# Attention contexts by eight 32x64 tiles of the array, query square sums by four 32-column tiles

## The diff under test

The context of a tile is taken as eight products of 32 rows by 64 columns: sequence `b` has its own 32 rows of the array and its own PSUM bank, the heads of either parity their own 64 columns. So the values lie once, in 64 columns, and not on a diagonal; the result lies as `oT` wants it, and one eviction replaces four. The banks hold one tile's results rather than two in turn. In layer 2 the square sums of four query chunks go to four strips of 32 columns, four products at a time, the roots of the key lengths come at query step 3 instead of 6, and the transpose of the first half's sums goes ahead of the keys' scaling. The zeroing of `vbd` falls away.

```diff
...
     if family(st) == "att":
         return dict(split=1, wq_hi=1, wq_split=1, q=16, q_sb=16, k=2, kk=1, v=1, v_sb=1, sc=8, biased=16, rowmax=8,
                     sub=8, ex=8, rsum=8, p=16,
-                    pt=8, pt_sb=8, pv=16, o=32, wo=2, zeroed=1, bm=16, sq=1, ssq=1, k_sb=1, q2=16,
-                     ss=16, ss_rows=2, rq=2)
+                    pt=8, pt_sb=8, pv=8, o=8, wo=2, zeroed=1, bm=16, sq=1, ssq=1, k_sb=1, q2=16,
+                     ss=4, ss_rows=2, rq=2)
     if family(st) == "self":
                     return dict(zeroed=1, qkv=5, q_sb=1, k_sb=1, v_sb=2, sc=8, sub=8, ex=8, rsum=8, p=8, pt=8, pt_sb=8, pv=8, c=8,
                     ct=8, ct_sb=8, wo=4)
...
         q2 = sb("q2", [P, 4 * TOK])
         kbd = sb("kbd", [P, BATCH * 2 * KEYS])
         vbd = sb("vbd", [P, TILES * 256])
+
+        values_of = vbd[:, 0:TILES * 64].rearrange("p (t d) -> p t d", d=64)
         oT = sb("oT", [P, 16 * 512])
         vself = oT[:, 8 * 512:16 * 512]
+        query_sums = oT[:, 7 * TOK:8 * TOK]
         bm = sb("bm", [P, TILES * 16 * KEYS])
         mask_u8 = sb("mask_u8", [P, 2 * TOK], U8)
         brow = sb("brow", [P, 2, 4, KEYS])
...
                 pool.tensor_tensor(w_lo[:, 0:TOK], att_w[:, 0:TOK], w_hi[:, 0:TOK], ALU.subtract)\
                     .then_inc(s["wq_split"], 1)
 
-                if layer == 2 and "att1" in stages:
-                    pool.memset(kbd[:, :], 0.0).then_inc(s["zeroed"], 1)
-                else:
-                    chain.step(pool.memset(vbd[:, :], 0.0))
-                    pool.memset(kbd[:, :], 0.0).then_inc(s["zeroed"], 1)
+                pool.memset(kbd[:, :], 0.0).then_inc(s["zeroed"], 1)
                 if layer == 1:
                     pool.wait_ge(c_mask, 16)
                     pool.wait_ge(c_brow, 16)
...
                                   start=True, stop=True)
                     last.then_inc(s["ssq"], 1)
 
-                def query_norm(k):
-
-                    half, g2, h4 = Q_ORDER[k]
-                    pe.wait_ge(*s.at("q2", k + 1))
-                    if k == 8:
+                def query_norms(n):
+
+                    pe.wait_ge(*s.at("q2", 4 * n + 4))
+                    if n == 2:
                         pe.wait_ge(*s.at("k_sb", 1))
-                    window = sm("headsel", HEADSEL - (SEQ * h4 + 2 * g2), P)
-                    mm(psum[:, (4, 7)[half], :], window, q2[:, (k % 4) * HALF:(k % 4 + 1) * HALF],
-                       start=k % 8 == 0, stop=k % 8 == 7).then_inc(s["ss"], 1)
+                    for k in range(4 * n, 4 * n + 4):
+                        half, g2, h4 = Q_ORDER[k]
+                        window = sm("headsel", HEADSEL - 2 * g2, SEQ)
+                        last = mm(psum[SEQ * h4:SEQ * h4 + SEQ, (4, 7)[half], :], window,
+                                  q2[:, (k % 8) * HALF:(k % 8 + 1) * HALF], start=g2 == 0, stop=g2 == 1)
+                    last.then_inc(s["ss"], 1)
 
 
                 for k, (half, g2, h4) in enumerate(Q_ORDER):
...
                     hs = slice(half * HALF, (half + 1) * HALF)
                     mm3(psum[:, Q_BANKS[k % 3], :], (w_hi[:, c * P:(c + 1) * P], w_lo[:, c * P:(c + 1) * P]),
                         (in_hi[:, hs], in_lo[:, hs]), True, True).then_inc(s["q"], 1)
-                    if layer == 2 and k == 4:
+                    if layer == 2 and k == 3:
                         key_norms()
-                    if layer == 2 and k >= 2:
-                        query_norm(k - 2)
+                    if layer == 2 and k >= 5 and k % 4 == 1:
+                        query_norms(k // 4 - 1)
                 if layer == 2:
-                    query_norm(14)
-                    query_norm(15)
+                    query_norms(3)
                 pe.wait_ge(*s.at("q_sb", 16))
                 pe.wait_ge(*s.at("kk", 1))
                 pe.wait_ge(*s.at("v_sb", 1))
...
                     last.then_inc(s["pt"], 1)
 
                 def contexts(t):
+
+
                     pe.wait_ge(*s.at("pt_sb", t + 1))
-                    if t >= 2:
-                        pe.wait_ge(*s.at("o", 4 * t - 4))
-                    for bp in range(2):
-                        v0 = t * 256 + bp * P
-                        mm(psum[:, 3 + 2 * (t % 2) + bp, :], vbd[:, v0:v0 + P], pT[:, t % 2, :], start=True, stop=True)\
-                            .then_inc(s["pv"], 1)
+                    if t >= 1:
+                        pe.wait_ge(*s.at("o", t))
+                    for b in range(4):
+                        r = slice(32 * b, 32 * b + 32)
+                        heads = pT[r, t % 2, :].rearrange("p (g q x) -> p q g x", g=2, q=2)
+                        for par in range(2):
+                            last = mm(psum[64 * par:64 * par + 64, 3 + b, 0:256], values_of[r, t, :],
+                                      heads[:, par, :, :], start=True, stop=True)
+                    last.then_inc(s["pv"], 1)
 
                 o = oT[:, :].rearrange("p (n c i) -> p c n i", c=8, i=SEQ)
 
...
                         pe.wait_ge(*s.at("biased", 2 * TILES))
                     if t >= 6:
                         project(0, ((0, 1, 2), (3, 4, 5), (6, 7))[t - 6])
-                pe.wait_ge(*s.at("o", 4 * TILES))
+                pe.wait_ge(*s.at("o", TILES))
                 project(1, range(8))
 
             def self_attention(st):
...
                 layer = int(st[3])
                 kv = kbd[:, :].rearrange("p (b q k) -> p b q k", q=2, k=KEYS)
                 nk = sm("null_key")
+
+                def query_rows(half):
+                    dve.wait_ge(*s.at("ss", 2 * half + 2))
+                    dve.transpose(query_sums[:, half * HALF:(half + 1) * HALF], psum[:, (4, 7)[half], :])\
+                        .then_inc(s["ss_rows"], 1)
+
                 split_input(st)
                 dve.wait_ge(*s.at("zeroed", 1))
                 dve.wait_ge(*s.at("k", 2))
...
                     nrm = oT[:, 4 * TOK:4 * TOK + BATCH * KEYS]
                     chain.step(ts(nrm, nrm, 1e-12, None, ALU.max))
                     chain.step(dve.reciprocal(nrm, nrm))
+                    query_rows(0)
                     chain.step(tt(flat, flat, nrm, ALU.mult))
 
                     chain.step(ts(flat, flat, sm("qs2"), sm("ks2"), ALU.mult, ALU.mult))
...
                     dve.sem_inc(s["kk"], 1)
 
                 dve.wait_ge(*s.at("v", 1))
-                vb = vbd[:, :].rearrange("p (t b d) -> p t b d", b=4, d=64)
-                for b in range(4):
-                    r = slice(32 * b, 32 * b + 32)
-                    chain.done(tt(vb[r, :, b, :], psum[r, 2, :].rearrange("p (t d) -> p t d", d=64),
-                                  rw("null_value_row")[r, :].unsqueeze(1).broadcast_to([32, TILES, 64]), ALU.subtract))
-                chain.wait()
-                dve.sem_inc(s["v_sb"], 1)
+                tt(values_of, psum[:, 2, :].rearrange("p (t d) -> p t d", d=64),
+                   rw("null_value_row").unsqueeze(1).broadcast_to([P, TILES, 64]), ALU.subtract).then_inc(s["v_sb"], 1)
                 rqv = rq[:, :].rearrange("p (g b q) -> p g b q", g=2, q=2)
 
                 if layer == 2:
-
-                    for half in range(2):
-                        dve.wait_ge(*s.at("ss", 8 * half + 8))
-                        dve.transpose(q2[:, (4 + half) * HALF:(5 + half) * HALF], psum[:, (4, 7)[half], :])\
-                            .then_inc(s["ss_rows"], 1)
+                    query_rows(1)
 
                 def query_scales(half):
 
...
                 def query_roots(half):
                     act.wait_ge(*s.at("ss_rows", half + 1))
                     r = rq[:, :].rearrange("p (g b q) -> p g q b", g=2, q=2)[:, :, :, 16 * half:16 * half + 16]
-                    rows = q2[:, (4 + half) * HALF:(5 + half) * HALF].rearrange("p (b x) -> p x b", x=SEQ)
+                    rows = query_sums[:, half * HALF:(half + 1) * HALF].rearrange("p (b x) -> p x b", x=SEQ)
                     fn(r, rows[:, 0:4, :].rearrange("p (g q) b -> p g q b", g=2), ACT.Sqrt).then_inc(s["rq"], 1)
 
                 for k, (half, g2, h4) in enumerate(Q_ORDER):
                     act.wait_ge(*s.at("q", k + 1))
                     if layer == 2:
-                        if k >= 4:
-                            act.wait_ge(*s.at("ss", k - 3))
-                        fn(q2[:, (k % 4) * HALF:(k % 4 + 1) * HALF], psum[:, Q_BANKS[k % 3], :], ACT.Square,
+                        if k >= 8 and k % 4 == 0:
+                            act.wait_ge(*s.at("ss", k // 4 - 1))
+                        fn(q2[:, (k % 8) * HALF:(k % 8 + 1) * HALF], psum[:, Q_BANKS[k % 3], :], ACT.Square,
                            scale=1.0 / WSCALE)\
                             .then_inc(s["q2"], 1)
                     fn(q[:, g2, h4, 16 * half:16 * half + 16, :],
                        psum[:, Q_BANKS[k % 3], :].rearrange("p (b i) -> p b i", i=SEQ), ACT.Copy,
```

(17 more changed lines are left out.)

## What the kernel has to compute

```python
q = (xn @ Wq).reshape(b, n, HEADS, DIM_HEAD).transpose(0, 2, 1, 3)
kv = xn @ Wkv
k, v = (kv[..., :DIM_HEAD], kv[..., DIM_HEAD:])
nk = jnp.broadcast_to(null_kv[0], (b, 1, DIM_HEAD))
nv = jnp.broadcast_to(null_kv[1], (b, 1, DIM_HEAD))
k = jnp.concatenate([nk, k], axis=1)
v = jnp.concatenate([nv, v], axis=1)
q = l2norm(q) * q_scale        # layer 2 alone
k = l2norm(k) * k_scale        # layer 2 alone
sim = jnp.einsum('bhid,bjd->bhij', q, k) * SCALE
...
attn = jax.nn.softmax(sim, axis=-1)
out = jnp.einsum('bhij,bjd->bhid', attn, v)
out = out.transpose(0, 2, 1, 3).reshape(b, n, HEADS * DIM_HEAD)
```

## Baseline

| | |
|---|---|
| median of 3 runs | 679.36 us |
| profiled execution, its own time / its span | 680.17 / 678.4 us |
| mean granted TensorE clock | 0.951 |
| busy: TensorE, VectorE, ScalarE, GpSimd | 583.1, 500.8, 441.0, 122.4 us |
| context evictions (ScalarE, 64x512), 64 in both attentions | 43.5 us |
| context products (64 instructions, 128x512) | 30.8 us |
| query square sums, layer 2 (32 instructions, 128x512) | 16.0 us |
| attention of layer 1, its loop's first scores to its last projection | 140.0 to 190.6 us |
| attention of layer 2, its loop's first scores to its last projection | 335.0 to 389.3 us |

### Its profile

How to read it: one execution, slowest core, us unless ns; L and a number is a source line. 1 busy time by engine, 2 the same in 40 slices (tenths; PEclk the granted TensorE clock), 3 DMA queues, 4 the chain that set the end, 5 groups by cost and what they waited for, 6 DMA issues and landing times.

```text
span 678.4 us, 10917 instructions
## 1 busy us (share of the span) xinstructions
PE 583.1 (86%) x3344; PEld 324.5 (48%) x3344; DVE 500.8 (74%) x1171; ACT 441.0 (65%) x819; POOL 122.4 (18%) x136
## 2 busy tenths in 40 slices
PE   3993993999987999979999976686999997979996
PEld 2451872566433444435565445562344442445554
DVE  4879555745066799984996077848599999879998
ACT  6643662449748999865649457337999964457773
POOL 0003758435100000038055031300000000000000
PEclk9996896999998999989989998988999997989999
DMA  8603211000020111100000000001121111001110
GB/s 331 253 3 102 52 41 47 1 1 0 1 99 29 35 33 61 63 0 1 0 1 1 0 0 2 1 0 33 31 64 31 31 59 52 1 23 27 48 46 31
DMA packets 10637, 27.75 MB, mean 41 GB/s; under 512 B 1904, under 2 KB 4336, under 8 KB 10336
## 3 DMA queue, kind: packets, MB, share of 16 engines
q1 hardware_dynamic: 9488, 24.09, 10.5%
q0 software_dynamic: 960, 1.97, 1.2%
q10 hardware_dynamic: 144, 1.15, 0.5%
HBM read 25.10 MB, written 2.10 MB: 40 GB/s over the span
## 4 chain that ended last, share of the span: by engine, by line
PE 55%; DVE 21%; ACT 10%; issue 7%; POOL 4%; DMA 2%; DVEq 0%; POOLq 0%; ACTq 0%; SPq 0%
PE psum L709 12%; PE psum L711 11%; PE psum L710 11%; PE psum L1020 4%; PE psum L884 3%; ACT oT L2090 2%; ACT big L1885 2%; PE psum L1012 2%; DVE oT L1722 1%; PE psum L927 1%; POOL h L647 1%; POOL gate_wtd L633 1%; POOL h L659 1%; DVE w_lo L1334 1%; PE psum L717 1%
## 5 line engine op out<-in xcount | busy, mean ns | idle before, releaser
L709 PE MATMUL psum<-in_hi,w_hi 128*128 128x512 f16 x264 | 103.3, 391 | 4.3 <-DVE w_lo L1334 2.6
L710 PE MATMUL psum<-in_lo,w_hi 128*128 128x512 f16 x264 | 103.2, 391 | 0.0
L711 PE MATMUL psum<-in_hi,w_lo 128*128 128x512 f16 x264 | 102.8, 389 | 0.0
L1354 DVE TENSOR_TENSOR h_lo<-h,h_hi 128x512 f16<-128x512 f32 x128 | 86.8, 688 | 12.1 <-ACT h L1966 10.4
L1966 ACT ACTIVATE h<-psum,w_bias 128x512 f32<-128x512 f32 x128 | 86.9, 684 | 1.4 <-PE psum L711 1.2
L1964 ACT ACTIVATE h_hi<-psum,w_bias 128x512 f16<-128x512 f32 x80 | 55.2, 690 | 13.2 <-PE psum L711 11.2
L709 PE MATMUL psum<-h_hi,w_hi 128*128 128x512 f16 x128 | 49.1, 383 | 0.3
L710 PE MATMUL psum<-h_lo,w_hi 128*128 128x512 f16 x128 | 49.1, 383 | 0.0
L711 PE MATMUL psum<-h_hi,w_lo 128*128 128x512 f16 x128 | 48.9, 382 | 0.0
L2090 ACT ACTIVATE oT<-psum,small 64x512 f32<-64x512 f32 x64 | 43.5, 680 | 3.0 <-PE psum L1012 1.7
L709 PEld LDWEIGHTS psum<-in_hi,w_hi 128*128 128x128 f16 x264 | 26.4, 100 | 37.1 <-issue 11.5
(11 more groups left out here) (293 smaller groups left out, 1359.9 us busy)
## 6 DMA issues: line engine op xcount, KB each, us to landing
w_stage<-in_ffn_w SPq DMA_DIRECT2D x16, 514.5 KB, 3.6
w_stage<-in_ffn_w SPq DMA_DIRECT2D x8, 386.5 KB, 3.2
q<-in_ffn_w SPq DMA_DIRECT2D x6, 512.0 KB, 12.7
w_stage<-in_cond_w SPq DMA_DIRECT2D x2, 960.0 KB, 6.4
att_w<-in_att_w SPq DMA_DIRECT2D x1, 1120.0 KB, 10.8
att_w<-in_att_w ACTq DMA_DIRECT2D x1, 1120.0 KB, 5.8
vbd<-in_ffn_w SPq DMA_DIRECT2D x2, 512.0 KB, 16.1
small<-in_small SPq DMA_DIRECT2D x1, 578.0 KB, 3.6
```

The source lines that it names most:

```text
L709: mm(out, w[0], x[0], start=start, stop=False)
L710: mm(out, w[0], x[1], start=False, stop=False)
L711: return mm(out, w[1], x[0], start=False, stop=stop)
L1354: tt(h_lo[:, r, :], h32[:, r, :], h_hi[:, r, :], ALU.subtract).then_inc(s["hid"], 1)
```

## Timing with the edit

The kernel now needs 1.5% less time.

The changed kernel took 668.72 us (666.56 to 671.64 in 4 runs), the kernel before 679.24 us in 4 runs: ratio 0.9845, 95% interval 0.9804 to 0.9885. On another chip the ratio was 0.9786 (0.9742 to 0.9831). The profiled execution took 668.08 us, its span is 666.3 us.

What follows compares the result with a forecast made beforehand. The prediction took TensorE and ScalarE to bind the attention loop together, TensorE alone after the change. Loops 4 us, last evictions 3 and the second attention's head 4 made 11 us off 679.4: 668 us, range 658 to 680.

Steps and rivals of the forecast that it cites:

- The cost of the tiled products: Context products in both attentions' loops: eight products, 16 instructions of 256 columns, estimated at 1.5 us a tile against 1.94 now.
- the danger: Tiles not overlapping beyond 0.153 us an instruction: contexts 0.5 us dearer in each of 16 tiles, 684 us; slower given 0.10.
- In the first attention's loop both engines are full, and it falls to 3.7 us a tile.: First attention's tile loop: TensorE and ScalarE bind together; ScalarE falls to about 2.4 us, period from 3.95 to about 3.7.
- a wait: Context banks without double buffering: a product waits for the previous eviction, said to end two microseconds before its turn.
- The second attention's loop is like the first's: Second attention's tile loop: period near 4.1 us, taken as alike; 0.25 us over some 16 tiles in all, 4 us.
- The last eviction: Each attention's end, between last product and projection: 2.79 less 1.25, 1.5 us, twice, 3 us.
- The head of the second attention, 4 us: Square sums in four column tiles let TensorE fall to ScalarE's 1.25 us from 1.51 a query step; 16 steps, 4 us.

## Looking back

### Why the prediction came out, and which steps of it failed

The forecast was 668 us, 11 us less than before; measured were 668.7 us and a ratio of 0.9845 (0.9804 to 0.9885). The direction held. That the number fits so well is luck, for errors cancelled. Counted were 3.5 us in the first attention, 3.5 us in the second one's loop and end, 4 us in its head and nothing elsewhere. The two profiles have 5.7 us, a loss of 0.7 us, 7.7 us, and 0.6 us lost elsewhere, together 12.1 us.

The main cause of the gain: in the first attention's loop the context products of a tile fell from 1.73 to 0.62 us (start to start) and their eviction from 2.79 to 1.11 us, which together took the stretch from the first scores to the last projection from 50.0 to 44.3 us; and in the second attention's head square sums that fell from 16.0 to 4.3 us busy, with earlier key roots and one value copy, cut 30.0 to 22.3 us. A kernel with the context part alone had 44.2 and 29.4 us there, one with the query part alone 50.0 and 24.6 us.

**The cost of the tiled products** was estimated at 1.5 us a tile, and the danger was named that they would keep the 0.153 us an instruction that 32-row products of another stage showed. They took 0.62 us, 0.039 us an instruction. The other stage's instructions return to one strip of 32 rows eight times, while here each pair goes to a tile of its own; that this makes the difference is likely, but no run changed it alone. The Trainium skill, TensorEngine Tiling (Array Packing), Key Properties, says that tiles operate independently and can load weights and multiply in parallel. The trace agrees, since 16 instructions that would take 3.4 us end to end (256 columns at half of the 0.43 us for 512) took 0.62 us.

**In the first attention's loop both engines are full, and it falls to 3.7 us a tile.** The busy times before bear out the first half: TensorE and ScalarE each had nearly no idle time in a period of 3.95 us. The period fell further than forecast, to 3.12 us on average. TensorE was still busy for 12.5 of 13 us there.

The forecast also dismissed a wait: with one copy of the result banks it held that the previous eviction ends two microseconds before its turn. In the trace the products start 0.14 us behind the end of the eviction (158.35 and 158.49 us). In the loop this costs little. The first tile's products, which wait for no eviction, start 1.83 us behind the start of the scores ahead of them, the later ones 1.94 or 1.95 us, so 0.1 us a tile. But once in each attention, behind its last scores, TensorE idles 1.78 us for the eviction.

With the eviction put back to four pieces of 0.68 us each the period went to 4.74 us, nearly all of it at full clock, then the clock fell there too (0.73, then 0.50), and the whole went to 684.9 us. The Trainium skill, TensorEngine Tiling (Array Packing), PSUM Bottleneck, says that tiling speeds up TensorE but not the evacuation of PSUM. That run agrees: its tiled products were as fast, and TensorE idled 1.73 us in a period for the eviction. Which of the two reliefs alone would have given how much stays open.

**The second attention's loop is like the first's** was wrong, and it is the step that failed outright. There the scores are also scaled by the query lengths on VectorE, and GpSimd's steps come 3.6 to 4.8 us apart, before and after the change to within 0.01 us while the clock was 1.00. So the context products, whose cost fell by 1.1 us a tile, do not set the spacing. VectorE does in large part: in the step of 4.8 us and the one of 3.6 us behind it, it goes from one instruction to the next with hardly a gap in both kernels, and it was busy 10.7 of 12 us in both. In the step of 4.13 us it waits 0.8 us for scores; TensorE takes these up behind transposes, and the transposes need GpSimd's weights. No run changed VectorE's or GpSimd's work, so this is read from the trace and not tested. TensorE was busy 11.8 of 12 us before and yet did not decide.

The forecast had counted 3.5 us for this loop and its end; the stretch became 0.7 us longer. That is this error and the next one together. When filler products kept the clock up, the stretch was 3.3 us shorter than before: 0.6 us ahead of the last scores, where 2 us had been counted, and 2.7 us behind them, where it had been 1.5.

**The clock was not in the sum.** The relief made TensorE idle in that loop: busy 8.9 of 12 us. Its granted clock then stood at 0.52 for 14 us, 1.2 GHz most of that time, and scores of a tile took 3.5 rather than 1.9 us. A second profile of the same kernel had 0.50 over 15 us. With six filler products a tile in the idle time the clock stayed at 1.00, 2.4 GHz, and the stretch fell from 54.4 (56.9 in the second profile) to 50.4 us. So the fall costs 4 to 6.5 us in that stretch. In the first attention six projection instructions at a clock of 0.60 took 4.44 us rather than 2.74, 1.7 us. The time behind the second attention is 2.0 us longer, of which 1.4 us lies in the next stage's first eight product instructions (5.13 rather than 3.70 us, at a clock of 0.58). With the filler these took 3.70 us, and the time behind was 0.9 us longer than before; that rest stays open.

**The last eviction** was to give 1.5 us in each attention. Before, TensorE idled 1.18 us for it ahead of the last 16 projection instructions, in both attentions. Now they run on without idle time behind the last products of the projection's first half, so the term was about right, 1.2 us each. In the first attention the clock took its 1.7 us in the same part.

**The head of the second attention, 4 us** was 7.7 us. Its mechanism was right, TensorE's square sums off ScalarE's way and the key roots earlier, but the term was mis-sized. A query step of 1.51 us was to fall to 1.25 us; the 0.42 us that ScalarE waited in it already left 1.09 us, and it fell to 0.95 us where ScalarE bound it. The chain key roots, reciprocal of 6.8 us, keys, values, which now ends last, began 6 us earlier. With the key roots put back to where they were and all else changed, the head took 26.9 us: of the 7.7 us, 4.6 go with the order of two steps, and the tiled sums and the one value copy without it give 3.1. With the order and the sums old and the contexts new it was 29.4, held by the square sums: the values lay ready 1.7 us ahead of the first scores. So the order alone should give nothing either, but that was not run.

Not explained is 1.2 us ahead of the first attention. The six profiles of the experiments start it at 122.8 to 124.8 us, those of before and after at 125.3 and 124.1. Two of these are of the same kernel, the changed one, and differ by 0.9 us; no run was made for it.

### What to carry to other kernels

A loop in which TensorE is busy 98% of the time need not be bound by it: look for an engine whose steps keep their spacing whatever TensorE does, and count a saving on TensorE only where its own end releases the next step. Where a saving leaves TensorE idle, read the granted clock in the rows behind the idle time, price the products there at both levels of the clock, and try filler products in the gap. When a change gives up a second copy of a buffer, lay out the cycle eviction, product, whatever stands behind them in order, and check that its sum is under the period.

### What the runs showed of the hardware

- Eight products of 32 rows by 64 columns in float32, two instructions each, started within 0.62 us; 32 instructions of 32 rows by 128 columns, eight after each other on a row strip, had needed 0.15 us each. Four products of 128 rows by 32 columns and 512 columns moved, eight instructions, ended after 1.07 us, nearly the same as the two instructions of one product of full width (1.02 us).
- How a copy is cut decides ScalarE's time: 128 partitions by 1024 elements took 1.11 us, four pieces of 64 partitions by 512 took 2.79 us for the same data.
- The granted clock fell to 0.52 behind a stretch in which TensorE was busy 8.9 of 12 us, and stayed down for 14 us although TensorE was then busy 12.6 of 14.4 us. It kept to 1.00 in the one profile with filler products in the same loop. The onset differed by several us between two profiles of one kernel.
